# Normalised rows of query pairs 1 to 7: turned through a DRAM scratch and 32x32 blocks on VectorE in place of TensorE's transposes

### Which function is being tuned?

```python
x = x + tanh(g_xattn[0]) * attn(layernorm(x), ctx_1024, Wq, bq, Wk, bk, Wv, bv, Wo, bo)
x = x + tanh(g_ffn[0])   * ffn(layernorm(x), Wg, bg, W1, W2)

def attn(x, ctx, ...):
    q, k, v = x @ Wq.T + bq, ctx @ Wk.T + bk, ctx @ Wv.T + bv
    p = softmax(q @ k.T / sqrt(256), axis=-1)
    return (x + p @ v) @ Wo.T + bo
```

### What was edited?

Pair 0 stays as it was. For pairs 1 to 7, SyncE stores xn to a DRAM scratch in runs of 32 floats (two transfers a pair), waits for them, and reads the pair back into the memory of `wq`, so that each 32x32 block lies where its transpose belongs; VectorE turns the blocks with one instruction into the memory of `wq_c`; ScalarE writes the high part in two halves; GpSimd writes the low part in two halves. The places of the instructions in each engine's list change with it.

```diff
         minus_half = sb("minus_half", [P, TILES])
         xn = sb("xn", [P, 2, D])
+        x_blocks = wq[:].rearrange("p h (b a j) -> p h b a j", b=4, a=DC)
+        x_turned = wq_c[:].rearrange("p h (b a i) -> p h b a i", b=4, a=DC)
+        x_scratch = nc.dram_tensor("x_scratch", [GROUPS, 2, 4, P, DC, 32], F32)
         xnT_hi = sb("xnT_hi", [P, 2, DC, Q], F32R)
         xnT_lo = sb("xnT_lo", [P, 2, DC, Q], F32R)
...
             return P if n < FULL else REST
-        def xn_bank(g):
-            return B if g == 0 else T
+        def xnT_part(w, g, h):
+            return w[:, g % 2, :, h * P:(h + 1) * P].rearrange("p a (i b) -> p b a i", b=4)
         def z_bank(t):
...
                 sp.dma_start(wg[:], Wg).then_inc(ld["wg"], 16)
                 sp.dma_start(bg_wide[:], row(bg).to_broadcast([P, E])).then_inc(ld["wg"], 16)
+            def write_x(g):
+                sp.wait_ge(s_xn, 2 * g + 2)
+                for h in range(2):
+                    sp.dma_start(x_scratch[g, h].rearrange("q p a j -> p a q j"),
+                                 xn[:, h, :].rearrange("p (a q j) -> p a q j", a=DC, q=4)).then_inc(s_xw, 16)
+            def read_x(g):
+                if g >= 2:
+                    sp.wait_ge(s_xnT, g)
+                sp.wait_ge(s_xw, 32 * g)
+                sp.dma_start(x_blocks.rearrange("p h b a j -> p h (b a j)"),
+                             x_scratch[g].rearrange("h q (i b) a j -> (q i) h (b a j)", b=4)).then_inc(s_xb, 16)
             sp.wait_ge(s_wvo_mm, 1)
             sp.dma_start(w1, W1.rearrange("e r d -> (e r) d").rearrange("(a p) d -> p a d", p=P)
...
                              ).then_inc(ld["w2"], 16)
+            write_x(1)
+            read_x(1)
             sp.wait_ge(s_vo_lo, KT)
             sp.wait_ge(s_ones, 3)
...
                          ).then_inc(s_voHi, 16)
             sp.dma_start(f32(VO_lo[REST:P, FULL, :]), f32(VO_lo[0:STACKED, FULL, :])).then_inc(s_voLo, 16)
+            write_x(2)
+            read_x(2)
             sp.wait_ge(s_voHi, 16)
             sp.wait_ge(s_voLo, 16)
...
                 sp.dma_start(f32(pT_hi[REST:REST + OVER, FULL, :]), f32(pT_hi[STACKED:REST, FULL, :])
                              ).then_inc(s_stack, 16)
+                if g + 3 < GROUPS:
+                    write_x(g + 3)
+                    read_x(g + 3)
             for t in range(0, TILES - 2, 2):
...
                                    ALU.subtract).then_inc(s_pT_lo, 1)
+            def xnT_low(g):
+                pool.wait_ge(s_xnT_hi, 2 * g + 1)
+                for h in range(2):
+                    pool.tensor_tensor(xnT_part(xnT_lo, g, h), x_turned[:, h], f32(xnT_part(xnT_hi, g, h)),
+                                       ALU.subtract).then_inc(s_xnT_lo, 1)
             x_moments(0)
             x_moments(1)
+            xnT_low(1)
             x_moments(2)
...
                     z_moments(0, TILES - 6, 1)
                 for i in range(NP):
+                    if i == (2 if g == 0 else 3) and g + 2 < GROUPS:
+                        xnT_low(g + 2)
                     pT_low(g, i)
                     if i == 2 and g + 3 < GROUPS:
...
                     transpose_wo_centred()
-            def transpose_xn(g):
-                pe.wait_ge(s_xn, 2 * g + 2)
-                if g >= 1:
-                    pe.wait_ge(s_resid, max(g - 1, 1))
-                if g == 2:
-                    pe.wait_ge(s_xnT_lo, 2)
+            def transpose_first_xn():
+                pe.wait_ge(s_xn, 2)
                 for dc in range(DC):
                     for h in range(2):
                         at = dc * Q + h * P
-                        mm = pe.transpose(xn_bank(g)[:, at:at + P], xn[:, h, dc * P:(dc + 1) * P], ident[:])
+                        mm = pe.transpose(B[:, at:at + P], xn[:, h, dc * P:(dc + 1) * P], ident[:])
                 mm.then_inc(s_xnT, 1)
             pe.wait_ge(s_ones, 4)
-            transpose_xn(0)
+            transpose_first_xn()
             pe.wait_ge(s_woT, 1)
...
                 if i == 0:
-                    pe.wait_ge(s_xnT_hi, g + 1)
-                    pe.wait_ge(s_xnT_lo, g + 1)
+                    pe.wait_ge(s_xnT_hi, 2 * g + 1)
+                    pe.wait_ge(s_xnT_lo, 2 * g + 1)
                 bank = bank_of_slot(slot(g, i))
                 for j, n in enumerate(PIECES[i]):
...
                     pe.wait_ge(s_woT_lo, 1)
                 else:
-                    pe.wait_ge(s_xnT_lo, min(g + 2, GROUPS))
                     pe.wait_ge(s_resid, g)
                 for h in range(2):
...
                 elif n == 6:
                     spread_max(0)
-                elif n == 8:
-                    transpose_xn(1)
             def transpose_z(t):
...
             for i in range(NP):
                 scores(1, i)
-                if i == 3:
-                    transpose_xn(2)
             project(1)
             transpose_weights(0)
...
                 if g > 2:
                     spread_max(g - 1)
-                    if g + 1 < GROUPS:
-                        transpose_xn(g + 1)
                 scores(g, 1)
                 scores(g, 2)
...
                     if g == 2 and i == 3:
                         spread_max(1)
-                        transpose_xn(3)
                 weigh(g - 2, NP - 3)
                 if g + 1 < GROUPS:
...
                 act.wait_ge(ld["x0" if g < GROUPS // 2 else "x1"], 16)
                 act.wait_ge(s_xsh, g + 1)
-                if g >= 1:
-                    act.wait_ge(s_xnT, g)
+                if g == 1:
+                    act.wait_ge(s_xnT, 1)
+                elif g >= 2:
+                    act.wait_ge(s_xw, 32 * (g - 1))
                 for h in range(2):
                     act.activation(xn[:, h, 0:D - 1], tile_of(2 * g + h)[:, 0:D - 1], ACT.Identity, bias=x_shift[:, h:h + 1],
...
             def xnT_high(g):
                 act.wait_ge(s_xnT, g + 1)
-                act.activation(flat(xnT_hi[:, g % 2]), xn_bank(g)[:], ACT.Copy).then_inc(s_xnT_hi, 1)
+                if g == 0:
+                    act.activation(flat(xnT_hi[:, 0]), B[:], ACT.Copy).then_inc(s_xnT_hi, 1)
+                    return
+                if g >= 2:
+                    act.wait_ge(s_proj, g - 1)
+                for h in range(2):
+                    act.activation(xnT_part(xnT_hi, g, h), x_turned[:, h], ACT.Copy).then_inc(s_xnT_hi, 1)
             act.wait_ge(s_small, 1)
...
             keep_scores(1, 2)
             exponentials(0, 3)
+            xnT_high(2)
             keep_scores(1, 3)
-            xnT_high(2)
             pT_high(0, 3)
             keep_scores(1, 4)
...
                     keep_scores(g, i)
                     if i == 3 and g == 2:
-                        xnT_high(g + 1)
                         exponentials(g - 1, 0)
                         exponentials(g - 1, 1)
                     pT_high(g - 1, i - 3)
                     exponentials(g - 1, i - 1)
-                    if i == 3 and 2 < g < GROUPS - 1:
+                    if i == 5 and g < GROUPS - 1:
                         xnT_high(g + 1)
                 if g + 2 < GROUPS:
...
                     dve.bn_aggr(x_mv[:, h, :], x_bn[:, h, :]).then_inc(s_xmv, 1)
-            def xnT_low(g):
-                dve.wait_ge(s_xnT_hi, g + 1)
-                dve.tensor_tensor(flat(xnT_lo[:, g % 2]), xn_bank(g)[:], f32(flat(xnT_hi[:, g % 2])), ALU.subtract
-                                  ).then_inc(s_xnT_lo, 1)
+            def first_xnT_low():
+                dve.wait_ge(s_xnT_hi, 1)
+                dve.tensor_tensor(flat(xnT_lo[:, 0]), B[:], f32(flat(xnT_hi[:, 0])), ALU.subtract).then_inc(s_xnT_lo, 1)
+            def turn_x(g):
+                dve.wait_ge(s_xb, 16 * g)
+                if g >= 2:
+                    dve.wait_ge(s_xnT_hi, 2 * g - 1)
+                    dve.wait_ge(s_xnT_lo, 2 * g - 1)
+                dve.transpose(x_turned.rearrange("p h b a i -> p (h b) a i"),
+                              x_blocks.rearrange("p h b a j -> p (h b) a j")).then_inc(s_xnT, 1)
             for u in range(DC * 4):
...
                                              in1=f32(flat(woT_hi[:])), op0=ALU.mult, op1=ALU.subtract
                                              ).then_inc(s_woT_lo, 1)
-            xnT_low(0)
+            first_xnT_low()
             x_statistics(1)
             dve.wait_ge(s_wvo_hi, 1)
...
             VO_low(8)
             VO_low(9)
-            xnT_low(1)
+            turn_x(1)
             for n in range(10, KT):
                 VO_low(n)
...
                 dve.tensor_tensor(dst, z_bank(t), f32(hi), ALU.subtract).then_inc(s_zT_lo, 1)
+            turn_x(2)
             set_max(1, 0)
-            xnT_low(2)
             set_max(1, 1)
             set_max(1, 2)
...
                 set_max(g, 0)
                 less_max(g - 1, 3)
-                if g + 1 < GROUPS:
-                    xnT_low(g + 1)
                 if g + 2 < GROUPS:
                     x_statistics(g + 2)
```

(4 more changed lines are left out.)

### Where does the old version spend its time?

The page is one execution under the profiler, slowest core; times in us unless marked ns, Lnnn a source line. Parts: engine busy times, 40 slices in busy tenths (PEclk is TensorE's granted clock), DMA queues, the critical chain, the costliest instruction groups (busy, mean ns, idle before and its releaser), DMA issues.

```text
span 262.7 us, 5658 instructions
## 1 busy us (share of the span) xinstructions
PE 256.1 (97%) x2092; PEld 252.4 (96%) x2092; DVE 194.4 (74%) x472; ACT 152.0 (58%) x330; POOL 101.9 (39%) x138
## 2 busy tenths in 40 slices
PE   7899999999999999999999999999999999999995
PEld 6899999999999999999999999999998999999984
DVE  0886697897977985977788578668584596778783
ACT  3464635897566665574764664555694364555631
POOL 1021010473471373365176136238569052333220
PEclk9999999999999999999999999999999999999999
DMA  6770500100000000000000000000000011011112
GB/s 186 259 309 24 138 1 0 34 0 2 10 4 0 10 2 0 13 1 4 10 2 0 13 0 0 3 9 2 11 3 1 0 39 38 12 36 42 41 40 84
DMA packets 8131, 9.11 MB, mean 35 GB/s; under 512 B 3797, under 2 KB 6440, under 8 KB 7848
## 3 DMA queue, kind: packets, MB, share of 16 engines
q1 hardware_dynamic: 7560, 8.75, 10.1%
q10 hardware_dynamic: 544, 0.00, 0.1%
HBM read 5.98 MB, written 2.10 MB: 31 GB/s over the span
## 4 chain that ended last, share of the span: by engine, by line
PE 87%; DVE 3%; DMA 2%; ACT 2%; POOL 2%; issue 1%; SPq 1%; DVEq 0%; ACTq 0%; POOLq 0%
PE S L470 14%; PE S L472 13%; PE S L471 13%; PE A L470 11%; PE A L472 11%; PE A L471 10%; DMA ctx_nat<-in_ctx 2%; PE B L751 1%; PE T L720 1%; PE T L471 1%; PE T L470 1%; PE T L472 1%; PE T L572 1%; PE A L751 1%; POOL pT_lo L416 1%
## 5 line engine op out<-in xcount | busy, mean ns | idle before, releaser
L470 PE MATMUL S<-xnT_hi,KQ_hi 128*128 128x256 f32 (+1 forms) x208 | 59.0, 284 | 0.0
L472 PE MATMUL S<-xnT_hi,KQ_lo 128*128 128x256 f32 (+1 forms) x208 | 58.3, 280 | 0.0
L471 PE MATMUL S<-xnT_lo,KQ_hi 128*128 128x256 f32 (+1 forms) x208 | 58.2, 280 | 0.0
L470 PE MATMUL A<-VO_hi,pT_hi 128*128 128x258 f32 x192 | 55.4, 288 | 0.0
L472 PE MATMUL A<-VO_hi,pT_lo 128*128 128x258 f32 x192 | 54.5, 284 | 0.0
L471 PE MATMUL A<-VO_lo,pT_hi 128*128 128x258 f32 x192 | 54.3, 283 | 0.0
L416 POOL TENSOR_TENSOR pT_lo<-ctx_nat,pT_hi 128x512 fp32r<-128x512 f32 (+1 forms) x28 | 33.8, 1213 | 48.2 <-ACT pT_hi L957 48.1
L416 POOL TENSOR_TENSOR pT_lo<-sT_odd,pT_hi 128x512 fp32r<-128x512 f32 (+1 forms) x28 | 33.9, 1214 | 37.3 <-ACT pT_hi L957 37.2
L470 PEld LDWEIGHTS S<-xnT_hi,KQ_hi 128*128 128x128 f32 (+1 forms) x208 | 38.3, 184 | 0.5 <-issue 0.5
L471 PEld LDWEIGHTS S<-xnT_lo,KQ_hi 128*128 128x128 f32 (+1 forms) x208 | 38.3, 184 | 0.0
L472 PEld LDWEIGHTS S<-xnT_hi,KQ_lo 128*128 128x128 f32 (+1 forms) x208 | 38.3, 184 | 0.0
(11 more groups left out here) (198 smaller groups left out, 644.5 us busy)
## 6 DMA issues: line engine op xcount, KB each, us to landing
X<-in_x SPq DMA_DIRECT2D x2, 1024.0 KB, 10.6
out<-X SPq DMA_DIRECT2D x7, 256.0 KB, 2.0
ctx_nat<-in_ctx SPq DMA_DIRECT2D x2, 512.0 KB, 5.5
ctx_nat<-in_ctx SPq DMA_DIRECT2D x2, 256.0 KB, 3.6
w_kv<-in_L_ffn_W SPq DMA_DIRECT2D x1, 512.0 KB, 3.9
w_out<-in_L_ffn_W SPq DMA_DIRECT2D x2, 256.0 KB, 4.9
pT_lo<-pT_hi SPq DMA_DIRECT2D x8, 63.0 KB
wq<-in_L_xattn_Wq SPq DMA_DIRECT2D x1, 256.0 KB, 4.5
```

The costliest lines, as they stand in the source:

```text
L470: pe.matmul(dst, lhs_hi, rhs_hi, start=first, stop=False)
L471: pe.matmul(dst, lhs_hi, rhs_lo, start=False, stop=False)
L472: return pe.matmul(dst, lhs_lo, rhs_hi, start=False, stop=last)
```

### How long did it take before?

| | us |
|---|---|
| median of 3 runs | 264.77 (264.73 to 264.82) |
| the profiled execution's own time | 264.53 |
| its span in the profile | 262.7 |
| TensorE matmul busy | 256.1 (97%) |
| VectorE busy | 194.4 (74%) |
| ScalarE busy | 152.0 (58%) |
| GpSimd busy | 101.9 (39%) |
| TensorE's share of the chain that ended last | 87% |

### Did it help?

Slower: a run takes 2.6% more time than it did.

The changed kernel took 270.79 us (median of 6 runs, 270.08 to 273.89) against 264.75 us before: 1.026 times as long, with a 95% interval of 1.020 to 1.032. The profiled execution took 270.45 us, with a span of 268.4. The runs fall apart by the granted TensorE clock: 270.08 to 270.45 us at a mean of 0.998 to 0.999, 271.14 at 0.992, 273.84 and 273.89 at 0.981.

A forecast was written before the change was run, and what follows sets the result against it. TensorE, 97% busy, was taken to bound the kernel: 264.8 us before, plus 8 for pair 2's delay, less 3 given back by five pairs, makes 269.8 us, with a range of 265.5 to 275.5.

The forecast's parts named there:

- The main cause: Pair 2 has no room for its DRAM trip: rows normalised at 48.4 us, turn listed ahead of set_max(1, 0), started at 51.7.
- TensorE bounds the kernel: Whole kernel: TensorE is 97% busy and hardly waits, so time comes from its matmuls or a wait that reaches it.
- 4.2 us of transposes go: Pairs 1 to 7 on TensorE: the change removes 28 transposes, 4.2 us in all, 0.6 a pair.
- should give back 5 x 0.6 = 3.0 us: Pairs 3 to 7: rows normalised some 15 us before VectorE's turn leave room, so 0.6 us a pair returns, 3.0 in all.
- should push the rows to about 49.5: Pair 1's longer hand-over among the VO parts delays pair 2's normalised rows from 48.4 to about 49.5 us.
- The trip of pair 2, 10 us for stores and read: After rows at 49.5 us, two stores land about 5.5 us later, at 55; the 256 KB read lands at 59.5.
- The delay is 8 us: transpose_max(1) starts near 68.5 us, 60.4 before; TensorE never makes this up; the delay already holds pairs 1 and 2's savings.
- the three maxima and the fold: Behind pair 2's turn on VectorE: 8.1 us before, with 0.7 of another operation; forecast from near 60.5 to near 68.
- The smaller allowances behind the read and behind the fold: Pair 2's chain: read at 59.5 us to turn's end near 60.5; fold's end near 68 to transpose_max(1) near 68.5.

### Why the prediction held, and where it was off

**The main cause** was named: the changed kernel is slower because pair 2's normalised rows reach VectorE late, while everything that TensorE needs next is listed behind them. With the trip of pair 2 alone taken back to TensorE's transposes the kernel took 265.51 us in place of 270.79. With the trip kept, but its rows normalised 13 us sooner, it took 266.56. With VectorE's turn of pair 1 and ScalarE's high part moved up as well it took 263.91, which is faster than the 264.75 before. These last two do the same work as the changed kernel, so its loss is the place in the lists and not the price of the trip.

**"TensorE bounds the kernel", and 4.2 us of transposes go:** this held. In the steady stages a pair takes 20.5 to 20.6 us after 20.9 to 21.1. TensorE's matmul busy time fell by 2.1 us in those stages (105.7 to 103.6) and by no more than that in the whole kernel (256.1 to 254.0). The likely reason is that the last matmul ahead of a gap counts with its whole 0.28 us, where in an unbroken run one starts every 0.12 us, and gaps were added elsewhere.

**Five pairs "should give back 5 x 0.6 = 3.0 us":** this term was mis-sized. With only pairs 3 to 7 on the new path the kernel took 263.40 us, 1.3 less than before. The room for the trip was there, and no such pair waited for it. But a steady pair gave back 0.5 us and not 0.6. Pair 3's share went into a wait of 0.4 for VectorE's last step of the maximum over keys (the fold), and 0.5 us were lost near the end, where VectorE and GpSimd each multiply half of the last tile by its gate: VectorE's half came behind GpSimd's and took 0.83 us in place of 0.43. The Trainium skill, in SBUF — State Buffer, Who interferes with whom, states that a VectorE instruction with two SBUF inputs contends with a GpSimd instruction that reads SBUF. The trace agrees where the two start within 0.07 us of each other: both halves have two SBUF inputs, and the second to start is the longer one in either order (GpSimd 0.86 us as the second and 0.61 as the first, VectorE 0.83 and 0.43).

**Pair 1's longer hand-over "should push the rows to about 49.5":** its sign was right and it was priced too low. Pair 2's rows came at 50.1 us, and TensorE itself stood idle for 2.4 us before the first scores of pair 1, which the sum had only as a shift of the rows. The turn (0.7 us), the high part in two halves (1.1) and GpSimd's low part in two (1.7) are one chain of 3.5 us, where ScalarE and VectorE took 0.6 and 0.7 before. With pairs 3 to 7 on the new path, adding pair 1 alone costs 2.1 us (265.51 after 263.40).

**The trip of pair 2, 10 us for stores and read:** too long. From the issue of the first store to the read's landing it took 6.6 us (50.2 to 56.8): 3.8 to the read's issue and 2.8 for the read. The loads of the expert weights W2 (4.9 us), from which the stores were priced, were a poor measure. They were issued 0.4 us behind a load of 512 KB on the same queue; whether that made them long was not tried. The turn ended at 57.5 and not 60.5.

**"The delay is 8 us":** it was 5.4 at the point that the prediction took, TensorE's transpose of pair 1's maximum. The trip was 3.4 us shorter than forecast. Against that, the rows came 0.6 later, and the three maxima and the fold took 8.3 us and not 7.5, since VectorE waited 0.75 for scores that ScalarE had copied late. The smaller allowances behind the read and behind the fold were 0.7 too long. Behind this point the sum had only gains. In fact a wait of 1.1 us for the low part of the first expert weights followed, since ScalarE was behind as well, then 0.4 for the next fold, and 0.8 was lost in the last stretch: 0.5 at the halved multiplication by the gate, 0.3 behind VectorE's last instruction, for which no cause was found. The steady stages gave back 2.0. So the delay was over-priced by 2.6 us and the gain behind it by about 3.3 (0.3 us of span lost, 3.0 forecast to be gained), and the two errors nearly cancel. That 269.8 stands so close to 270.8 is luck.

**What the prediction left out is the clock.** Half of the changed kernel's runs have a mean granted clock of 0.992 or less, and are 0.7 to 3.8 us longer than the others. In the kernel with pair 2 alone sent back, the trace shows the clock at half (1.2 GHz) for 3.3 us, from 1.2 us after the idle stretch of 2.4 us. The changed kernel's trace has the same idle stretch and keeps the full clock, so the stretch does not bring the lower clock each time. The Trainium skill, in TensorE: Matmul & The Clock Gate, Part 1, says that a hardware block sets the array's clock by how busy TensorE has been. The traces go with this: the kernel with pair 1's turn moved up, which has no such idle stretch, shows 0.998 to 1.000 in ten runs of ten. With pair 1 alone sent back, where the longest wait of that stage is 1.5 us, one run of four shows 0.994. For the 273.9 us runs of the changed kernel no trace was taken, so where in them the clock was low is open.

### What carries over to other kernels?

A transfer that replaces work on the bounding engine pays only where its source is ready early enough. Look for the pair, tile or stage with the shortest time between the producer and the first instruction that stands behind the consumer in its list, for it sets the loss, while the steady stages only set the gain. Move the producer up before giving the path up. And price a hand-over by its whole chain over all engines: each link that moves to a slower engine or is cut in two lengthens it even if no engine is full.

### What did the runs show of the hardware?

- Storing 128 KB from SBUF to DRAM in runs of 128 bytes took 2.5 to 3.3 us from issue to landing (median 2.6), and reading 256 KB back in runs of 1,024 bytes 2.6 to 3.4 (median 2.7). I had priced two such stores at 5.5 us; pair 2's read could be issued 3.8 us after the first.
- VectorE's turn of 32x32 blocks over 128x512 float32 took 0.70 to 0.73 us in the changed kernel, about as much as a subtraction of that size with one input in PSUM (0.69).
- The price of an idle stretch of TensorE can be more than the stretch. With 2.4 us of waiting, four runs of ten of one kernel had a granted clock of 0.994 and were about 1.5 us longer than the other six. In the one of the four that was traced, the clock was at half for 3.3 us behind the wait.
- Two instructions on VectorE and GpSimd that start 0.04 to 0.07 us apart took 0.43 and 0.86 us with VectorE first, and 0.83 and 0.61 with GpSimd first. TensorE's wait behind them was 1.0 us in the first case and 1.5 in the second.
